# Graph layer read-back: who adds the four partial sums of a node row, GpSimd and VectorE or VectorE and TensorE

**Trace summary.** The page is one execution under the profiler, slowest core; times in us unless marked ns, Lnnn a source line. Parts: engine busy times, 40 slices in busy tenths (PEclk is TensorE's granted clock), DMA queues, the critical chain, the costliest instruction groups (busy, mean ns, idle before and its releaser), DMA issues.

```text
span 1701.3 us, 32277 instructions
## 1 busy us (share of the span) xinstructions
PE 1384.7 (81%) x8002; PEld 1129.1 (66%) x8002; DVE 1341.1 (79%) x4705; ACT 641.8 (38%) x1673; POOL 1181.8 (69%) x893
## 2 busy tenths in 40 slices
PE   5999968798988887999999999997511228999996
PEld 4777755555555666877888787886411117999996
DVE  6888859998888787888988888885309986778786
ACT  6777452222222222332333333333202446444443
POOL 5111228888888888888888888888867742667775
PEclk9999969899999898999999999999855559999998
DMA  9920056777766667777777777777668721000000
GB/s 298 411 100 0 1 174 93 106 90 89 86 89 90 88 88 101 96 98 99 108 98 102 99 103 102 99 101 95 84 93 263 236 75 55 25 25 25 25 25 28
DMA packets 161771, 172.62 MB, mean 101 GB/s; under 512 B 16053, under 2 KB 155746, under 8 KB 161672
## 3 DMA queue, kind: packets, MB, share of 16 engines
q0 software_dynamic: 78336, 71.34, 37.3%
q1 hardware_dynamic: 81472, 98.40, 17.7%
q10 hardware_dynamic: 1864, 1.85, 0.4%
HBM read 61.20 MB, written 110.32 MB: 101 GB/s over the span
## 4 chain that ended last, share of the span: by engine, by line
DMA 29%; PE 17%; issue 17%; POOL 10%; DVE 7%; POOLq 1%; DVEq 1%; ACT 1%; SPq 0%; ACTq 0%
DMA sums_d<-arena,rows_to 28%; POOL sums_d L650 9%; PE bank L1798 8%; PE bank L1785 8%; DVE x L1344 1%; DVE h L1266 1%; DVE h L1265 1%; DVE hT L1214 1%; DVE stats L1308 1%; DVE hT L1219 0%; DVE hT L1211 0%; PE bank L1667 0%; DMA arena<-sums_d 0%; DMA hid<-in_L_ffn_W_dram 0%; DVE mv L1314 0%
## 5 line engine op out<-in xcount | busy, mean ns | idle before, releaser
L650 POOL DMA_INDIRECT sums_d<-arena,rows_to x544 | 852.9, 1568 | 195.0 <-issue 116.2
L1667 PE MATMUL bank<-arena,hT 128*128 128x256 f32 x1088 | 275.8, 399 | 0.0
L933 ACT COPY arena<-bank 128x512 f32<-128x512 f32 x272 | 159.4, 586 | 294.7 <-PE bank L1667 273.4
L1667 PEld LDWEIGHTS bank<-arena,hT 128*128 128x128 f32 x1088 | 210.4, 202 | 28.1 <-ACT arena L933 0.2
L617 POOL TENSOR_TENSOR rstd<-var,half_power 128x1 f32<-128x1 f32 (+2 forms) x87 | 62.1, 714 | 231.5 <-ACT var L864 141.6
L926 ACT COPY hT<-bank 128x512 f32<-128x512 f32 x136 | 79.7, 586 | 313.4 <-PE bank L1657 313.4
L1677 PE MATMUL bank<-h,hT 128*128 128x294 f32 (+2 forms) x480 | 143.4, 399 | 50.3 <-DVE h L1246 46.2
L1657 PEld LDWEIGHTS bank<-hT 128*128 128x128 f32 x1088 | 146.4, 199 | 55.8 <-issue 41.5
L1657 PE MATMUL bank<-hT 128*128 128x128 f32 x1088 | 153.0, 285 | 21.1 <-issue 13.5
L1266 DVE TENSOR_SCALAR h<-iota,hT 128x128 f32<-128x128 f32 x441 | 163.7, 372 | 0.0
L1214 DVE TENSOR_SCALAR hT<-iota,edge 128x128 f32<-128x128 f32 x544 | 154.4, 370 | 0.0
(11 more groups left out here) (238 smaller groups left out, 3169.5 us busy)
## 6 DMA issues: line engine op xcount, KB each, us to landing
sums_d<-hT SPq DMA_DIRECT2D x40, 640.0 KB, 11.7
arena<-sums_d SPq DMA_DIRECT2D x96, 256.0 KB, 3.8
arena<-table_d SPq DMA_DIRECT2D x136, 128.0 KB, 2.5
sums_d<-arena,rows_to POOLq DMA_INDIRECT x544, 3.8
h<-table_d SPq DMA_DIRECT2D x54, 128.0 KB, 3.2
out_dram<-edge SPq DMA_DIRECT2D x12, 512.0 KB
table_d<-h SPq DMA_DIRECT2D x6, 896.0 KB, 4.3
x<-in_x_dram SPq DMA_DIRECT2D x5, 896.0 KB
```

What stands on the lines that cost most here:

```text
L650: pool.indirect_dma_start(out=sums_d[j], out_offset=bass.IndirectOffsetOnAxis(ap=rows_to[:, n, j:j + 1], axis=0), in_=sums[:, n * K + j, : ...
L933: nc.scalar.copy(sums[:, n * K + 2 * c:n * K + 2 * c + 2, :], bank[2 + c][:, :].rearrange("p (k n) -> p k n", n=D)).then_inc(s_sums, 1)
L1667: last = mm(bank[2 + c][:, (j % 2) * D:(j % 2 + 1) * D], mixT[:, n % 2, j, :], window[:, n * K + (j if gathered else 0), :], start=True, s ...
```

**Starting point.**

- measured, median of 3 (lowest to highest): 1704.37 us (1704.0 to 1704.38)
- profiled execution, its own time: 1702.94 us
- span of the profile: 1701.3 us
- busy: PE, DVE, ACT, POOL: 1384.7, 1341.1, 641.8, 1181.8 us
- first and last start of GpSimd's addition (L750): 1276.1 and 1381.0 us, 25 of them

**Reference program.**

```python
x = x + gnn(layernorm(x), edge_weight, W, b, src, dst)       # x: 6250 x 256, fp32; 100000 edges
x = x + ffn(layernorm(x))                                    # two experts of 8, chosen from the mean row

def gnn(x, edge_val, W, b, edge_row, edge_col):
    support = x @ W + b
    deg = segment_sum(vals, cols)                            # vals, cols: with self loops
    d_inv_sqrt = deg ** (-0.5)
    msgs = (support * d_inv_sqrt)[cols] * vals
    agg = segment_sum(msgs, rows)
    return agg * d_inv_sqrt
```

**Patch.** The sums 2, 3 and the sum of 0 and 1 are now added in PSUM by three matmuls with the identity, in banks 4 to 7, one for each slot. VectorE forms 0 + 1 one pair ahead of its update of `x`, and the update reads PSUM. TensorE takes the sums of pair p + 4 after its transposes of pair p; GpSimd only takes the roots. The transfers are the same.

```diff
@@ GpSimd
-            def pair(slot, turn, n=2):
-                pool.wait_ge(s_back[slot], 16 * K * turn)
-                a = back[:, slot * K:slot * K + 2, 0:n * D]
-                nc.gpsimd.tensor_tensor(a, a, back[:, slot * K + 2:slot * K + 4, 0:n * D], ALU.add).then_inc(s_pair, 1)
-
@@
-            for p in range(2):
-                pair(p, 1)
-            for p in range(SL):
-                pair((p + 2) % SL, (p + 2) // SL + 1)
-                root_rows(p, p % 2)
-            with pool.Fori(1, NP // SL - 1) as i:
-                for m in range(SL):
-                    pair((m + 2) % SL, i + (m + 2) // SL + 1)
-                    root_rows(SL * i + m, m % 2)
...
+            root_rows(0, 0)
+            with pool.Fori(0, NP // 2 - 1) as i:
+                for m in range(2):
+                    root_rows(2 * i + (m + 1), (m + 1) % 2)
@@ VectorE
+            def add_two(p, slot, turn):
+                dve.wait_ge(s_back[slot], 16 * K * turn)
+                a, c = (back[:, slot * K + k, :] for k in range(2))
+                nc.vector.tensor_tensor(a, a, c, ALU.add).then_inc(s_pair, 1)
+
             def new_rows(p, slot, n=2, before_it=True, two_before=True):
 
                 s = slot % 2
-                a, c = (back[:, slot * K + k, 0:n * D] for k in range(2))
-                dve.wait_ge(s_pair, p + 1)
-                me.add(nc.vector.tensor_tensor(a, a, c, ALU.add))
-                one = me.n
                 if before_it:
                     squares(p - 1, 1 - s)
-                a2 = a.rearrange("p (j d) -> p j d", d=D)
-                me.wait(one)
+                dve.wait_ge(s_summed, p + 1)
                 for m in range(n):
...
-                    last = nc.vector.scalar_tensor_tensor(out=xt, in0=a2[:, m, :], scalar=dis[:, t1], in1=xt, op0=ALU.mult, op1=ALU.add)
+                    last = nc.vector.scalar_tensor_tensor(out=xt, in0=bank[4 + slot][:, m * D:(m + 1) * D], scalar=dis[:, t1], in1=xt,
+                                                          op0=ALU.mult, op1=ALU.add)
                 last.then_inc(s_used, 1)
@@
             with dve.Fori(1, NP // SL) as i:
                 for m in range(SL):
                     p = SL * i + m
                     me.at(done + (p - 2) * one)
+                    add_two(p + 1, (m + 1) % SL, i + ((m + 1) // SL + 1))
                     new_rows(p, m)
@@ TensorE
+            def sums_of(p, slot, turn, n=2):
+                pe.wait_ge(s_back[slot], 16 * K * turn)
+                wait_from(pe, s_used, p - SL + 1)
+                to = bank[4 + slot][:, 0:n * D]
+                for k in (2, 3):
+                    mm(to, ident[:, :], back[:, slot * K + k, 0:n * D], start=(k == 2), stop=False)
+                pe.wait_ge(s_pair, p + 1)
+                mm(to, ident[:, :], back[:, slot * K, 0:n * D], start=False, stop=True).then_inc(s_summed, 1)
...
+            for p in range(SL):
+                sums_of(p, p, 1)
+            for p in range(SL):
+                turn_rows(p, p % 2)
+                sums_of(p + SL, p, 2)
+            with pe.Fori(1, NP // SL - 1) as i:
+                for m in range(SL):
+                    turn_rows(SL * i + m, m % 2)
+                    sums_of(SL * i + (m + SL), m, i + 2)
```

More of the change, by code:

```diff
@@ L361, in gnn_ffn_kernel @@
         s_back = [sem(f"s_back{n}") for n in range(SL)]
-        s_pair = sem("s_pair")
+        s_pair, s_summed = sem("s_pair"), sem("s_summed")
         s_used = sem("s_used")
@@ L755, in root_rows @@
                 root(2 * s, n)
-            assert NP % SL == 0
-            for p in range(2):
-                pair(p, 1)
-            for p in range(SL):
-                pair((p + 2) % SL, (p + 2) // SL + 1)
-                root_rows(p, p % 2)
-            with pool.Fori(1, NP // SL - 1) as i:
-                for m in range(SL):
-                    pair((m + 2) % SL, i + (m + 2) // SL + 1)
-                    root_rows(SL * i + m, m % 2)
-            for p in range(NP - SL, NP - 1):
-                pair((p + 2) % SL, (p + 2) // SL + 1, 1 if p + 2 == NP else 2)
-                root_rows(p, p % 2)
+            root_rows(0, 0)
+            with pool.Fori(0, NP // 2 - 1) as i:
+                for m in range(2):
+                    root_rows(2 * i + (m + 1), (m + 1) % 2)
             root_rows(NP - 1, (NP - 1) % 2)
@@ L1357, in _ @@
             me.at(done)
+            add_two(0, 0, 1)
+            add_two(1, 1, 1)
             new_rows(0, 0, before_it=False, two_before=False)
+            add_two(2, 2, 1)
             new_rows(1, 1, two_before=False)
             done += me.n
-            one = 4
+            one = 3
             for p in range(2, SL):
                 me.at(done + (p - 2) * one)
+                add_two(p + 1, (p + 1) % SL, (p + 1) // SL + 1)
                 new_rows(p, p % SL)
@@ L1755, in turn_rows @@
                     last.then_inc(s_ht, 1)
[L1757 to L1761, removed]
+            def sums_of(p, slot, turn, n=2):
[6 more added lines that the diff above has]
+                mm(to, ident[:, :], back[:, slot * K, 0:n * D], start=False, stop=True).then_inc(s_summed, 1)
+            assert NP % SL == 0
+            for p in range(SL):
[7 more added lines that the diff above has]
+                    sums_of(SL * i + (m + SL), m, i + 2)
+            for p in range(NP - SL, NP):
+                turn_rows(p, p % 2)
+                if p + SL == NP:
+                    sums_of(NP, 0, NP // SL + 1, 1)
             turn_rows(NP, 0, 1)
```

**After the run.** The kernel now needs 1.7% less time.

| | before | after |
|---|---|---|
| median (lowest to highest) | 1704.38 us (1704.0 to 1704.38) | 1674.34 us (1673.26 to 1675.71) |
| ratio, 95% interval | | 0.9826 (0.9814 to 0.9838) |
| profiled execution, its own time; span | 1702.94; 1701.3 us | 1675.71; 1674.1 us |
| busy in the span: PE, DVE, ACT, POOL | 1384.7, 1341.1, 641.8, 1181.8 us | 1443.3, 1308.5, 641.7, 1122.8 us |

A forecast was written before the change was run, and what follows sets the result against it. The prediction took VectorE, held up by GpSimd's addition, to bound the read-back. 24 steps x (4.38 - 3.3) = 26 us, less 3 us for the first pairs, gave 23 us saved: 1681 us, range 1675 to 1693.

The forecast's parts named there:

- VectorE sets the pace of the kernel before and is held up by GpSimd: Read-back: VectorE, busy 9.5 of 10 us, spends 2.31 of 4.38 us a pair on two updates beside GpSimd's 2.48 us addition.
- A pair will take 3.3 us: Read-back after the change: VectorE 3.03 us plus some 0.2 us of waits, transfers 3.13 us; reckoned 3.3 instead of 4.38 us.
- 3 us off for a later start: First pairs of the read-back: 3 us lost waiting for the next slot's data and for matmuls at 1.2 GHz.
- TensorE is off the path once its clock is up, at 2.1 us a pair: Read-back: TensorE needs 4.1 us a pair at first, then 2.1 us at the higher clock, 0.5 us a matmul.
- The clock will rise: Read-back: TensorE's clock, granted 0.50 (1.2 GHz), rises as in the scatter stage, where 0.98 was granted.
- The strongest way to end slower is a clock that stays at 1.2 GHz, 1709 us: Read-back: TensorE at 4.1 us plus 0.5 us of handovers a pair, 24 x 0.2 us more; chance of slower 0.04.

**Why the forecast was wrong, and what the change did.**

The forecast was 1681 us and the kernel took 1674.34 us: a gain of 30.0 us where 23 us had been expected. Of the 7 us between them, 4.2 lie in the time of a pair after the change, 0.6 in that before it, 1.0 in the later start, and 1.3 are open.

**Main cause of the gain, shown.** In the kernel before, VectorE's update of `x` took both tensors from SBUF and ran while GpSimd's addition of 128x1024 ran, which also reads SBUF, and VectorE was held until that addition had ended. Two updates then lasted 2.31 us instead of 0.88 us, and a pair of tiles took 4.41 us instead of 3.13 us. The hold lay in the first of the two updates: in the kernel before it lasted 1.91 us where 0.47 us is its usual time, and ended at 1343.66 us, 0.3 us after GpSimd's addition, which ran from 1340.89 to 1343.37 us.

```profile
1341.75 1.91 DVE L1344 SCALAR_TENSOR_TENSOR x<-arena,dis,x 128x256 f32 x1
```

Four kernels separate what held it:

| update of x reads | GpSimd's addition runs | two updates | time |
|---|---|---|---|
| SBUF | yes, on memory that nobody uses | 2.31 us | 1703.35 us |
| SBUF | no (sums 2 and 3 not added) | 0.86 us | 1668.49 us |
| PSUM | yes, on memory that nobody uses | 0.88 us | 1678.75 us |
| PSUM | no: the changed kernel | 0.88 us | 1674.34 us |

Within the first two rows, and within the last two, the kernels differ in GpSimd's addition alone. The two pairs of rows differ in more than where the update reads: those with PSUM also have TensorE's matmuls and VectorE's own addition a pair ahead. Either remedy alone was enough to free the update, and the change applies both. Taking the addition away, with nothing in its place, was worth 35.6 us. Moving the work to TensorE gave 30.0 us, of which the read-back accounts for 28.7 us.

The Trainium skill, "SBUF — State Buffer", section "Who interferes with whom", says that a VectorE instruction with two SBUF inputs contends with a GpSimd instruction that reads SBUF, that one with at most one SBUF input outside the two-port modes does not, and that what they contend for is an exclusive lock. The trace agrees with that rule: 2.31 against 0.88 us for the update, 414 ns with and without the addition for the moments. The same section names `tensor_scalar` among the operations that can contend through a two-port mode when their operands meet its conditions. VectorE's small addition of EPS to the variances, a `tensor_scalar` of 128x2, did grow from 169 to 530 ns when GpSimd's addition was put back into the changed kernel on unused memory; no run isolated the reason for that one.

**"VectorE sets the pace of the kernel before and is held up by GpSimd": right.** The table shows it.

**"A pair will take 3.3 us": the term that was mis-sized.** The forecast took VectorE's 3.03 us plus 0.2 us for waits, and a floor of 3.13 us for the transfers, and rounded up. It priced the 24 steps at 24 x 3.3 = 79.2 us; they took 75.0 us, 3.13 us each, so this term made the gain 4.2 us too small. The 0.2 us were not spent: where TensorE held nothing up, with one of the three matmuls left out or in the old kernel without GpSimd's addition, a pair took VectorE and the transfers 3.05 us. Nor was 335 GB/s, read while the first slots were filled, the most that the transfers can do, as these two kernels drew 346 and 348 GB/s over 35 us. The interval of one pair before, 4.38 us, also stood for an average of 4.41 us, 0.6 us over the stage. That the pace came out as near to 3.3 us as it did is in part luck, for it was TensorE, which the forecast had off the path, that held it above 3.05 us.

**"3 us off for a later start": 1 us too much.** The first update came 3.1 us later, at 1282.4 instead of 1279.3 us, but 1.1 us of that were there before the read-back began. From the first transfer to the first update it took 11.7 us instead of 9.7 us, so the change cost 2.0 us. The matmuls at 1.2 GHz account for it: from the landing of the first data to the update the three took 5.46 us, where GpSimd's and VectorE's additions had taken 3.20 us. The wait for the next slot's data, the other reason given, held nothing up. With the measured terms the sum is 24 x (4.41 - 3.13) - 2.0 = 28.7 us, against 23 us forecast.

**The last 1.3 us are open.** The read-back accounts for 28.7 us and the medians differ by 30.0 us. The changed kernel's executions spread over 2.5 us, and the kernel before ran from 1700.87 to 1706.2 us in another set of runs, so no trace says where the rest lies. The read-back's 28.7 us alone would give 1704.4 - 28.7 = 1675.7 us, just inside the range; the mis-sized terms took the time to its edge, and these 1.3 us over it.

**"TensorE is off the path once its clock is up, at 2.1 us a pair": wrong, by a misread row.** A matmul of 512 columns had been priced at 0.5 us, from 275.8 us for 1088 records of 256 columns. But that line executes 544 matmuls: each fp32 matmul leaves two records. Halving the count gives 0.51 us for 256 columns and 1.0 us for 512, so even the row read rightly is only a rough price. The chain of waits of the changed kernel shows the true one, 1.71 us for one matmul at the start (1.2 GHz) and 0.87 us after the clock had risen:

```profile
1276.90 3.75 PE bank L1754 x4
1280.65 1.71 PE bank L1756 x2
1282.36 2.01 PE bank L1754 x4
1284.37 0.87 PE bank L1756 x2
```

Later the chain runs from one pair to the next on TensorE alone, transposes (L1746), two matmuls (L1754) and the third (L1756):

```profile
1323.18 0.65 PE bank L1746 x4
1323.83 1.72 PE bank L1754 x4
1325.55 0.86 PE bank L1756 x2
1326.41 0.44 PE bank L1746 x4
1326.85 1.72 PE bank L1754 x4
1328.57 0.86 PE bank L1756 x2
```

So TensorE needs 3 x 0.86 us and 0.44 to 0.66 us for the four transposes, 3.0 to 3.2 us a pair, and was busy 34.33 of 35 us. It sets the new steady pace of 3.17 us: with one matmul less a step took 3.05 us, with one transfer less 3.16 us. The Trainium skill, "FP8 and Floating Point Precision", section "TensorE Precision Notes", says that true fp32 makes 4 passes through the array. The trace agrees with four passes if each takes one column in each cycle: 0.86 us at 2.4 GHz are 2064 cycles, and four times 512 columns are 2048. This error hardly hurt the forecast, since the 3.3 us allowed were more than TensorE turned out to need.

**"The clock will rise": right.** Granted was 0.50 to 0.51 (1.2 GHz) while TensorE idled from 1245 to 1275 us, 0.61 on average over the next 10 us, in which it worked from 1276.9 us on without a pause, and 1.00 (2.4 GHz) in the 10 us after that, with the engine busy 10.00 of them.

**"The strongest way to end slower is a clock that stays at 1.2 GHz, 1709 us": it did not happen, and was priced far too low.** With 1.71 us a matmul, three matmuls and 1.11 us of transposes are 6.2 us a pair, which is 24 x 1.83 = 44 us slower than the 4.41 us before by this estimate, and not 5 us. The change rested on the clock more than the forecast said.

**What bounds the pace below TensorE** is not settled. With one matmul left out of the changed kernel, and with GpSimd's addition left out of the old one, a step took 3.05 us, with VectorE busy 33.65 and 33.29 of 35 us and the transfers at 346 and 348 GB/s; no run relieved one of the two alone. VectorE waited for a transfer only 0.4 and 1.0 us of these 35 us, which points to VectorE's own work.

**To carry to other kernels.**

An instruction whose duration grows only where another engine's instruction lies over it is held, even if the profile calls it busy: compare its duration in a stretch where the other engine rests, or run the other engine's work on unused data. When VectorE has two SBUF operands beside a GpSimd instruction that reads SBUF, moving one operand to PSUM freed it here as well as taking the GpSimd work away did (0.88 and 0.86 us for two updates against 2.31 us). Before a matmul is priced from a group of the page, divide the group's records by the matmuls that the code executes there: an fp32 matmul was two of them.

**What the runs showed of the hardware that had not been expected.**

- With GpSimd busy 33.45 of 35 us, 28.0 of them with its addition, VectorE lost nothing on its updates from PSUM (476 ns against 477 ns), while a 128x2 addition of a constant, one of its smallest instructions, grew from 169 to 530 ns.
- The four transfers of a pair, 256 KB each, together reached 348 GB/s over 35 us, above the 335 to 337 GB/s with which the slots were first filled.
- TensorE at 1.2 GHz took 1.71 us for an fp32 matmul of 128x128 by 128x512, and 0.87 us at 2.4 GHz some 4 us later in the same kernel.
